# A two-MoE macaron layer on one core: routing by striking out the six best and searching the greatest slots, one shared expert of 352, the head of attention rearranged

### What is the reference?

```python
x = x + 0.5 * _L0_ffn_ref(_layernorm(x), gate_w, w_gate_up, w_down, ws_gate_up, ws_down)
x = x + _L0_attn_ref(_layernorm(x), wq, wk, wv, wo, q_norm_w, k_norm_w)
x = x + 0.5 * _L0_ffn_ref(_layernorm(x), gate_w, w_gate_up, w_down, ws_gate_up, ws_down)

# MoE: HIDDEN 256, FFN 176, 64 experts, TOP_K 6, shared FFN 2 * 176 = 352
scores = softmax(einsum('th,eh->te', x, gate_w))
topk_w, topk_ids = top_k(scores, 6)
topk_w = topk_w / (sum(topk_w) + 1e-20)
comb[t, topk_ids] += topk_w
g, u = split(einsum('th,efh->tef', x, w_gate_up))
routed = einsum('tef,ehf->th', silu(g) * u * comb[:, :, None], w_down)
sg, su = split(einsum('th,fh->tf', x, ws_gate_up))
shared = einsum('tf,hf->th', silu(sg) * su, ws_down)
out = routed + shared

# attention: 2 batches of 512, 32 heads, 8 key/value heads, head 64, window 128
xq, xk, xv = rms_norm(x @ wq.T), rms_norm(x @ wk.T), x @ wv.T
attn = softmax(q k / 8 + slope * dist, where -128 <= dist <= 0)
out = (attn v) @ wo.T
```

### Which lines change?

The routing no longer asks for the indices of the six greatest probabilities. It strikes them out with `match_replace` (on eight values, of which the last two are set to -2, and two padding columns of -2 take them), and what was struck out is the mask `sel`. The slot numbers of a token are then found as the six greatest of `key` (slot + 1 where chosen, 0 elsewhere) by `max`, instead of a product of 48 one-hots of 64 with the slots and a reduction. The six weights follow the order of these slots; they are found by comparing `key` with the six values, by 24 instructions (`weigh`) that stand in the routed loop, and one more scales them. The comparisons that make the one-hots over places and blocks take 16-bit operands. The shared expert is one of 352: per tile three transposes and three down matmuls instead of four and four, with `SPLIT` at tile 6 of 8, and the scaling of the block one-hots and the slot matmuls are in two halves. In attention the last pair of tiles is combined inside the loop that splits the turned rows, the bias table is made by ScalarE ahead of attention instead of by GpSimd, and `wo` comes in one load into a buffer of its own and is converted before the scores instead of between them.

```diff
+SC = 3
+SR = 2 * FFN - (SC - 1) * P
...
-        iota_r = sb("iota_r", [P, P])
+        iota_r = sb("iota_r", [P, P], F16)
...
-        hid = sb("hid", [P, 2, 2 * P])
+        hid = sb("hid", [P, 2, SC * P])
...
-        onehot = take(NT * TOPK * NE // 2).bitcast(BF16).rearrange("p (c e) -> p c e", e=NE)
-        pair_sum = take(NT * 3 * NE // 2).bitcast(BF16).rearrange("p (t k e) -> p t k e", k=3, e=NE)
...
+        left = take(NT * (NE + 2))
+        match = left[:, 0:TOPK * NE].rearrange("p (k e) -> p k e", e=NE)
+        left = left.rearrange("p (t e) -> p t e", t=NT)
+        key = take(NT, NE)
...
-        place_f = take(2, NT * TOPK)
+        place_f = take(2, NT * TOPK // 2).bitcast(F16)
...
-        SPLIT = 15
...
+        SPLIT = 6
...
-        RANKS_AT = 4
+        RANKS_AT = 1
...
+                sp.wait_ge(a["wlo"], 3)
+                sp.dma_start(wo32, wo_in).then_inc(s_wo, 16)
...
+            def add_shared(t):
+                g.wait_ge(m.half, t + 1)
+                g.tensor_tensor(x_res[:, t, :], shared_y[:, t, :], x_res[:, t, :], ALU.add
+                                ).then_inc(m.ysh, 1)
+
+            for t in range(SPLIT):
+                for r in range(2):
+                    g.wait_ge(m.silu, 2 * t + r + 1)
+                    if t >= 2:
+                        g.wait_ge(m.hT, t - 1)
+                    g.tensor_tensor(hid[:, t % 2, r * FFN:(r + 1) * FFN], silu[:, r, :], up[:, r, :],
                                     ALU.mult).then_inc(m.hid, 1)
+                if t >= 3:
+                    add_shared(t - 3)
+            g.wait_ge(m.tab, 32)
+            g.wait_ge(m.gid, 1)
+            for s in range(AHEAD):
+                gather(s, slot_row[:, s:s + 1])
...
-            g.wait_ge(moe[0].x, NT)
-            for h in range(HEADS):
-                ins = g.tensor_scalar(nbias[:, h, :], dist[:, :], float(ALIBI_RATIO ** h), None,
-                                      ALU.mult)
-            ins.then_inc(a["bias"], 1)
...
+            def turn_shared(t):
+                pe.wait_ge(m.hid, 2 * t + 2)
+                if t >= 2:
+                    pe.wait_ge(m.hT_sb, t - 1)
+                for k in range(SC):
+                    mm = pe.transpose(HT[t % 2][:, k * P:(k + 1) * P],
+                                      hid[:, t % 2, k * P:(k + 1) * P], ident[:, :])
+                mm.then_inc(m.hT, 1)
+
+            def down_shared(t):
+                if t == 0:
+                    pe.wait_ge(m.shifted, 1)
+                if t >= 2:
+                    pe.wait_ge(m.half, t - 1)
+                pe.wait_ge(m.hT_sb, t + 1)
+                for k in range(SC):
+                    rows_k = slice(0, P if k < SC - 1 else SR)
+                    mm = pe.matmul(Y[t % 2][:, 0:DIM], hidT[rows_k, t % 2, k, :], ws_dn[rows_k, k, :],
+                                   start=(k == 0), stop=(k == SC - 1))
+                mm.then_inc(m.down, 1)
+
+            pe.wait_ge(m.wsh, 64)
...
+            def owners():
...
-                for i in range(NT * TOPK):
+            def slot_rows(tiles):
+                for i in range(tiles[0] * TOPK, (tiles[-1] + 1) * TOPK):
...
-            for q in range(NSH + 2):
-                if q == RANKS_AT:
+                if tiles[-1] == NT - 1:
+                    mm.then_inc(m.ids, 1)
+
+            for t in range(NT + 2):
+                if t == SPLIT - 1:
+                    owners()
+                    slot_rows(range(NT // 2))
+                if t == SPLIT:
+                    slot_rows(range(NT // 2, NT))
+                if t < NT:
+                    for r in range(2):
+                        if t >= 1:
+                            pe.wait_ge(m.hid, 2 * t + r - 1)
+                        gate_up(r, lambda k: xT[:, k, t * P:(t + 1) * P], ws_gu[:, r])
+                if t == RANKS_AT:
                     ranks()
-                if q == SPLIT:
-                    slot_rows()
-                if q < NSH:
...
+                if 1 <= t <= NT:
+                    turn_shared(t - 1)
+                if t >= 2:
+                    down_shared(t - 2)
...
-            for q in range(NSH + 2):
-                if SCALE_AT <= q < SPLIT:
-                    scale_blocks(q - SCALE_AT)
-                if q == SPLIT:
-
-                    for t in range(SPLIT - SCALE_AT, NT):
-                        scale_blocks(t)
+            for t in range(NT + 2):
+                if t == SPLIT - 1:
+                    for j in range(NT // 2):
+                        scale_blocks(j)
+                if t < NT:
...
+                if t == SPLIT - 1:
+                    for j in range(NT // 2, NT):
+                        scale_blocks(j)
...
+            act.wait_ge(a["wlo"], 3)
+            act.wait_ge(moe[0].ysh, NT)
+            act.wait_ge(moe[0].tab, 32)
+            for h in range(HEADS):
+                e = nc.scalar.activation(nbias[:, h, :], dist[:, :], ACT.Copy,
+                                         scale=float(ALIBI_RATIO ** h))
+            e.then_inc(a["bias"], 1)
...
+                    if i == TB and b == 0:
+                        act.wait_ge(s_wo, 16)
+                        for j in range(4):
+                            part = slice(4 * j, 4 * j + 4)
+                            nc.scalar.activation(wo[:, 0, part, :], wo32[:, part, :], ACT.Copy,
+                                                 scale=W_SCALE).then_inc(a["wohi"], 1)
...
-                    if b == 0 and n < 16 and n % 4 == 3:
-
-                        act.wait_ge(s_wo, 16 * (n // 4 + 1))
-                        nc.scalar.activation(wo[:, 0, n - 3:n + 1, :], wo32, ACT.Copy,
-                                             scale=W_SCALE).then_inc(a["wohi"], 1)
...
             for t in range(NT):
-                ins = v.max_index(top_i[:, t, :].bitcast(U32), top_v[:, t, :], probs[:, t, :])
+                ins = v.match_replace(left[:, t, :], top_v[:, t, :], probs[:, t, :], -1.0)
             link(ins)
-            link(v.tensor_copy(top_f[:, :, :], top_i[:, :, 0:TOPK].bitcast(U32)))
-
+            v.tensor_scalar(sel, left[:, :, 0:NE], 0.0, None, ALU.is_lt).then_inc(m.sel, 1)
             v.wait_ge(s_const, N_CONST)
-            link(v.tensor_tensor(onehot[:, :, :],
-                                 iota_e[:, :].unsqueeze(1).broadcast_to([P, NT * TOPK, NE]),
-                                 top_f.rearrange("p t k -> p (t k)").unsqueeze(2).broadcast_to(
-                                     [P, NT * TOPK, NE]), ALU.is_equal))
-            by_token = onehot.rearrange("p (t k) e -> p t k e", k=TOPK)
-            link(v.tensor_tensor(pair_sum[:, :, :, :], by_token[:, :, 0:3, :],
-                                 by_token[:, :, 3:6, :], ALU.add))
-            link(v.tensor_tensor(sel, pair_sum[:, :, 0, :], pair_sum[:, :, 1, :], ALU.add))
-            v.tensor_tensor(sel, sel, pair_sum[:, :, 2, :], ALU.add).then_inc(m.sel, 1)
...
-            link(v.scalar_tensor_tensor(out=w_tok[:, :, :], in0=top_v[:, :, 0:TOPK], scalar=0.5,
-                                        in1=factor.unsqueeze(2).broadcast_to([P, NT, TOPK]),
-                                        op0=ALU.mult, op1=ALU.mult))
...
-            link(v.tensor_tensor(onehot_slot.rearrange("p (t k) e -> p t k e", k=TOPK), by_token,
-                                 slotm.unsqueeze(2).broadcast_to([P, NT, TOPK, NE]), ALU.mult))
-            link(v.tensor_reduce(slot_f[:, :], onehot_slot[:, :, :], AX.X, ALU.add))
-            link(v.tensor_copy(slot_u.bitcast(U32), slot_f[:, :]))
+            link(v.scalar_tensor_tensor(out=key[:, :, :], in0=slotm[:, :, :], scalar=1.0,
+                                        in1=sel, op0=ALU.add, op1=ALU.mult))
+            for t in range(NT):
+                ins = v.max(top_s[:, t, :], key[:, t, :])
+            link(ins)
+            link(v.tensor_scalar(slot_u.bitcast(U32).rearrange("p (t k) -> p t k", k=TOPK),
+                                 top_s[:, :, 0:TOPK], -1.0, None, ALU.add))
...
+
+            def weigh(t, part):
+                if part == 0:
+                    link(v.tensor_tensor(match, key[:, t, :].unsqueeze(1).broadcast_to([P, TOPK, NE]),
+                                         top_s[:, t, 0:TOPK].unsqueeze(2).broadcast_to([P, TOPK, NE]),
+                                         ALU.is_equal))
+                elif part == 1:
+                    link(v.tensor_tensor(match, match, probs[:, t, 0:NE].unsqueeze(1).broadcast_to(
+                        [P, TOPK, NE]), ALU.mult))
+                else:
+                    link(v.tensor_reduce(w_tok[:, t, :], match, AX.X, ALU.add))
...
+            def hidden(t, r):
+                v.wait_ge(m.silu, 2 * t + r + 1)
+                v.wait_ge(m.hT, t - 1)
+                v.tensor_tensor(hid[:, t % 2, r * FFN:(r + 1) * FFN], silu[:, r, :],
+                                GU[r][:, FFN:2 * FFN], ALU.mult).then_inc(m.hid, 1)
+
+            v.wait_ge(m.hT, SPLIT)
+            for r in range(2):
```

(128 more changed lines are left out.)

85 lines of the change are left out of this document (22 added, 63 removed).

### What did one profiled run look like?

One profiled execution on the slowest core, in us unless ns is written; L12 is line 12 of the kernel. 1 busy time (PEld: TensorE's weight loads), 2 busy tenths in 40 slices (PEclk: granted clock), 3 DMA queues, 4 the chain that ended last, 5 costly groups with the idle time before them and its releaser, 6 DMA issues.

```text
span 959.5 us, 16681 instructions
## 1 busy us (share of the span) xinstructions
PE 846.8 (88%) x5250; PEld 591.3 (62%) x5250; DVE 685.5 (71%) x1840; ACT 503.7 (53%) x1143; POOL 356.3 (37%) x376
## 2 busy tenths in 40 slices
PE   5898999999795888999989899999888899999950
PEld 4554665666472347899964399999655455556530
DVE  4976777776668886777647986776696677777637
ACT  3364665665320686665535875664525455656510
POOL 3446777777512800000000000000143677777720
PEclk9997999999997997999999999999989799999975
DMA  7704899896663242000002400000520489888738
GB/s 235 284 1 136 294 312 307 296 311 234 216 191 116 58 96 68 1 1 2 1 1 46 86 2 2 2 2 2 189 86 1 143 302 305 295 304 298 236 127 267
DMA packets 54388, 140.48 MB, mean 146 GB/s; under 512 B 8928, under 2 KB 31072, under 8 KB 54048
## 3 DMA queue, kind: packets, MB, share of 16 engines
q1 hardware_dynamic: 41632, 104.82, 34.1%
q0 software_dynamic: 12672, 34.62, 10.4%
HBM read 112.40 MB, written 20.71 MB: 139 GB/s over the span
## 4 chain that ended last, share of the span: by engine, by line
PE 53%; DVE 14%; DMA 11%; ACT 9%; issue 8%; POOL 4%; SPq 0%; DVEq 0%; ACTq 0%; POOLq 0%
PE bank L849 9%; PE bank L697 8%; DMA arena<-in_wr 7%; PE bank L629 5%; PE bank L836 5%; PE bank L823 5%; PE bank L876 4%; PE bank L628 4%; DVE x_res L1394 4%; PE bank L622 4%; ACT arena L1079 3%; DMA arena<-table_x,arena 2%; DVE arena L1484 2%; PE bank L686 2%; ACT arena L944 2%
## 5 line engine op out<-in xcount | busy, mean ns | idle before, releaser
L489 POOL TENSOR_TENSOR hid<-arena 128x176 f32<-128x176 f32 x30 | 33.3, 1122 | 378.8 <-ACT arena L939 378.8
L461 POOL DMA_INDIRECT arena<-table_x,arena x132 | 139.2, 1055 | 58.0 <-issue 27.1
L467 POOL DMA_INDIRECT parts<-arena x132 | 134.7, 1020 | 68.9 <-issue 28.0
L1090 ACT ACTIVATE arena<-arena 128x256 f32<-128x256 f32 (+1 forms) x256 | 109.1, 474 | 93.5 <-DVE arena L1498 91.8
L697 PE MATMUL bank<-arena 128*128 128x352 f16 x792 | 143.0, 318 | 10.2 <-DVE arena L1258 8.1
L1258 DVE SCALAR_TENSOR_TENSOR arena<-arena 128x704 f16<-128x704 f32 x132 | 117.9, 895 | 33.8 <-ACT arena L944 33.6
L1498 DVE CUSTOM_DVE_ANT_0 arena<-arena,bank 128x256 f32<-128x256 f32 (+1 forms) x256 | 88.3, 382 | 55.4 <-PE bank L823 54.8
L944 ACT ACTIVATE arena<-arena 128x704 f16<-128x704 f32 x132 | 104.6, 794 | 33.3 <-DMA arena<-in_wr 31.3
L849 PE MATMUL bank<-arena 128*128 128x65 f32 x896 | 119.5, 274 | 0.7 <-ACT arena L1108 0.5
L629 PE MATMUL bank<-arena 48*128 48x256 f32 x328 | 115.7, 433 | 0.0
L849 PEld LDWEIGHTS bank<-arena 128*128 128x128 f32 x896 | 113.6, 197 | 2.7 <-ACT arena L1108 1.1
(11 more groups left out here) (191 smaller groups left out, 1391.6 us busy)
## 6 DMA issues: line engine op xcount, KB each, us to landing
arena<-in_wm SPq DMA_DIRECT2D x60, 960.0 KB, 5.1
arena<-parts SPq DMA_DIRECT2D x16, 768.0 KB, 10.2
arena<-in_wr SPq DMA_DIRECT2D x60, 96.0 KB, 7.5
arena<-in_wm SPq DMA_DIRECT2D x12, 480.0 KB, 3.4
arena<-arena SPq DMA_DIRECT2D x64, 64.0 KB, 1.9
arena<-table_x,arena POOLq DMA_INDIRECT x132, 5.0
parts<-arena POOLq DMA_INDIRECT x132, 5.6
rows_or_wo<-in_wqn SPq DMA_DIRECT2D x1, 2048.0 KB, 16.9
```

Source lines behind the costliest of these rows:

```text
L461: g.indirect_dma_start(out=blk[:, slot], out_offset=None, in_=table_x[c], in_offset=bass.IndirectOffsetOnAxis(ap=index.bitcast(U32), axis= ...
L467: g.indirect_dma_start(out=parts[c], out_offset=bass.IndirectOffsetOnAxis(ap=index.bitcast(U32), axis=0), in_=y_sb[:, r], in_offset=None). ...
L1090: e = nc.scalar.activation(prob[:, n % 2, hh, c0:2 * P], scores[:, n % 2, hh, c0:2 * P], ACT.Exp, bias=low[:, n % 2, hh:hh + 1], scale=-1.0)
```

### How fast was the old version?

| | us |
|---|---|
| median of 3 runs | 966.49 |
| profiled execution, own time | 961.41 |
| span of its core | 959.5 |
| PE busy (88% of the span) | 846.8 |
| VectorE busy (71%) | 685.5 |
| ScalarE busy (53%) | 503.7 |
| GpSimd busy (37%) | 356.3 |

### What happened to the run time?

Run time went down by 3.1%.

The changed kernel takes 936.2 us (median of 4 runs, 935.23 to 937.56) against 966.32 us before: a ratio of 0.969, 95% interval 0.9675 to 0.9709, so 30.1 us faster.

A forecast was written before the change was run, and what follows sets the result against it. The prediction took VectorE's routing, then ScalarE's scaling of the block one-hots, to hold up each MoE head. Heads -25, weighing +6, attention -5 sum to -24 us, so 942.5 us, range 927 to 957.

The forecast's parts named there:

- Heads: Between logits and first routed block of each MoE: 15 us less VectorE work, 12.5 us counted per MoE, 25 in all.
- the way from the sorted probabilities to the mask: VectorE routing, per MoE: eight strike-outs and one comparison replace the 3072-wide one-hot and its adds, net about 4 us less.
- the way from the table of slots to each token's places: VectorE routing, per MoE: one 512-wide key and eight searches replace the product and its reduction, net about 5 us less.
- The 16-bit comparisons: VectorE, per MoE: sixteen one-hot comparisons become 16-bit, guessed at 0.4 us off each, 6 us.
- a lump of 2.5 us a head: MoE heads: part of VectorE's 15 us not arriving, as the shared expert must keep pace and two tiles follow the slot matmuls.
- Weighing: Routed loops: 24 instructions of about 0.57 us, mostly hidden in VectorE's idle time; charged 3 us per MoE, 6 in all.
- Attention: Attention stage: moved combine worth 2 us, wo conversions worth 4, bias on ScalarE costing 1; net 5 us less.
- Four conversions: Attention's score loop: four wo conversions of 1.05 us each leave it, worth 4 us.
- The moved combine: Attention's opening: the last pair's combine (4.74 us) leaves it and returns inside the split loop, worth 2 us.
- The bias table on ScalarE: Attention: making the bias on ScalarE was charged as a cost of 1 us.
- The feared slow way: VectorE's 16-bit work holds up GpSimd, heads gain only 4 us each, weighing lands whole: 981 us; slower given 0.05.

### Why was the prediction right on the sum and wrong on most of its terms?

The prediction was 942.5 us (927 to 957), from 966.5 less 25 us in the two MoE heads, plus 6 for weighing in the routed loops, less 5 in attention. Measured was 936.2 us. The sum held partly by luck, because errors went both ways: by the traces the heads gave 19 us instead of 25, the loops cost nothing instead of 6, and attention gave 9 us instead of 5 up to the first turned heads, 3 of which its rest took back.

**Main cause.** VectorE's routing was what the MoE heads waited for, and replacing its 3072-wide one-hot, product and reduction by strike-outs and searches shortened them. With the old routing put back alone the kernel took 950.07 us, 13.9 of the 30.1 us (17 by the ratios to the kernel before), and the heads took 66.7 and 64.9 us instead of 60.1 and 59.3. The second cause is the conversion of `wo`: with its four ScalarE instructions put back between the scores the kernel took 944.73 us, 8.5 us more. With both undone it took 960.2 us against 965.48 of the kernel before, so all the rest (the single shared expert with its order on PE, the 16-bit comparisons, the moved combine, the bias table) is worth about 5 us.

**Heads, 25 us claimed, 19 measured (8.4 + 10.6 by the two traces; up to 23 by other traces of the same heads).** The work that left VectorE was sized well where it was read from rows: the way from the sorted probabilities to the mask took 2.3 us instead of 7.5, and the way from the table of slots to each token's places 3.0 instead of 8.0, some 5 us each where 4 and 5 were claimed. The 16-bit comparisons, guessed at 0.4 us off each of sixteen, gave 2.4 us in each head (mean 1148 to 997 ns and 1115 to 957 ns), and none of it by the type: undisturbed, the wide one takes 0.94 us with 32-bit and with 16-bit operands alike. That term was a guess with no row behind it. The larger loss was one the prediction allowed for only as a lump of 2.5 us a head. PE finished the slot matmuls 14 us earlier, but VectorE had two parts of expert weights to do before it read the result, the list of rows, and stood 7.98 us waiting for ScalarE's conversion of these weights; behind that, PE waited 3.72 us and ran the next eight matmuls in 5.06 us. With only that order changed, the list was read at 54.9 instead of 60.6 us, the heads were 3.7 and 5.1 us shorter than in the changed kernel's trace (1.5 and 3.1 us shorter than in any trace with that order), and the kernel took 931.12 us. So the order costs the heads 5 to 9 us, about what they fell short by.

**Weighing, 6 us charged, nothing found.** The 24 instructions per loop that put the weights in the order of the slots were charged 3 us a loop. The idle time ahead of VectorE's hidden copy, from which that was read, was there (64.4 us before, 49.5 after), and the pitch of a block rose by only 0.08 us. Without the weighing the first loop took 178.97 us from the third to the last block, with it 179.03 us: what the loop gained it gave back in one more wait for a transfer. Over all eight traces the means of the loops with and without weighing differ by 0.9 us in the first and -0.3 us in the second. The step that failed is charging an engine's overflow to a loop that also waits for transfers: the chain of the first loop runs through four to six of them in every trace. That these waits take up the overflow is read from the chain and was not tested by itself.

**Attention, 5 us claimed, 9 found up to the first turned heads, from other terms.** Four conversions at their own 1.05 us were put at 4 us; put back, they cost 8.5 us, 8.0 of them in the stretch of the first scores (32.2 against 24.1 us). Their own 3.9 us do stand on the chain of waits. The mis-sized part is what a busy time leaves out: VectorE's half of the conversion waits behind each of them (1.0 us more of it on the chain), and PE's matmuls there take 7.5 us instead of 4.8, at a granted clock of 0.84 instead of 1.00. The moved combine was put at 2 us and gave 1.2: put back into the opening, the scores begin 72.4 instead of 71.2 us after the first combine. Attention's first matmuls came forward by 5.4 us, but then PE stood behind the combine in the splitting loop and ran twelve projection matmuls in 5.32 us. The bias table on ScalarE, charged 1 us, does not appear on the chain: it stands at 268.9 to 278.8 us, while the results are read back and the combine starts.

**The feared slow way did not come.** GpSimd was to be held up by VectorE's 16-bit work. Its shared hidden products became shorter instead, 807 ns mean against 1122, since the wide VectorE products that blocked them are gone: with the old routing put back alone the mean is 1071 ns.

### What carries over to other kernels?

When a long chain on one engine gets shorter, read what stands next in that engine's own order: an early instruction that waits for a slower neighbour can take back a good part of the gain (here 5 to 9 us of the heads), and moving it behind that work cost nothing here. Price an instruction inside a tightly coupled loop by what waits behind it on the other engines and by the clock that PE keeps, rather than by its own busy time. Measure a stretch to where the next stage starts, not to the first line of an instruction on the chain, and on more than one trace: the same head differed by 2 us between traces. And an experiment that changes values can change routing: compare block counts before comparing times.

### What did the runs show of the hardware?

The comparison that makes the one-hots, whose second operand is one value repeated along the row, gained nothing from 16-bit operands. VectorE before and after, one undisturbed comparison each, in order of time:

```profile
49.74 0.94 DVE L1245 TENSOR_TENSOR arena<-iota_r,arena 128x768 f16<-128x768 f32 x1
```

```profile
44.41 0.94 DVE L1256 TENSOR_TENSOR arena<-iota_r,arena 128x768 f16<-128x768 f16 x1
```

The Trainium skill, "VectorE: DVE Perf Modes", section "What auto-detection actually checks", says that the packed mode (2×_1P) is taken if every tensor is 16-bit with step ±1. The trace agrees as far as it goes: the repeated operand has step 0, and the time stays at 0.94 us. In the kernel before a sum of 512 whose operands both advance along the row took 0.42 us in 16 bits and 0.69 us in 32. No run gives the comparison itself such operands.

VectorE and GpSimd held each other up. In the kernel before, GpSimd's two hidden products took 4.19 us where one alone takes 0.56, while VectorE's 3.81 us product ran beside them:

```profile
37.35 4.19 POOL L489 TENSOR_TENSOR hid<-arena 128x176 f32<-128x176 f32 x2
```

```profile
36.79 3.81 DVE L1228 TENSOR_TENSOR arena<-arena 128x3072 f32<-128x3072 bf16 x1
```

The Trainium skill, "SBUF — State Buffer", section "Who interferes with whom", has it that a VectorE instruction with two inputs in this on-chip memory contends with a GpSimd instruction that reads it; these rows agree. VectorE is held up too: in the changed kernel its comparisons took 1.21 to 1.38 us beside GpSimd's work between 38.3 and 42.1 us, and 0.84 and 0.94 us undisturbed.

PE's clock fell to its lower level (1.2 of 2.4 GHz) during a wait in mid-head. The changed kernel by windows, PE alone (stretch, us, busy, granted clock, DMA share, GB/s):

```profile
57.00:62.80 5.80, 2.08 (x11) 0.85 0.00 0
62.80:68.00 5.20, 5.20 (x11) 0.51 0.22 63
```

PE was busy at a granted clock of 1.00 up to 59.1 us, then idle for 3.72 us; the clock was 0.50 when it resumed and 1.00 again from 68 us. The eight gate-up matmuls of the last shared tile took 5.06 us in between. With the list read first, which spares PE that wait, they took 2.53 us, and the clock was 1.00 from 58 to 66 us.
